# A graph layer's edge phase: eight edge slots filled at once, steps taken from eight stretches in turn, four slots of gathered rows, one-hots in pairs

## The edit

- There are eight slots of edge features instead of five, placed where the staging area of the later weights lies too, and all eight are loaded right behind x. Before, two were loaded once the indices were there and three once xn was stored. The load of W1 and W2 now waits for the edge slots that it overwrites.
- The step taken at position i * 8 + r is i + 5 r: eight stretches of five steps side by side, instead of steps in order.
- Gathered rows have four slots instead of five.
- A one-hot instruction builds two of a unit's four one-hots instead of one, into two buffers that steps use in turn. Semaphores count halves of a unit instead of quarters.
- The first step is added, made positive and multiplied by itself before VectorE adds the second; from then on VectorE adds one step ahead of the one-hots.
- The small product that marks a step's end has one column of f16 weights instead of 128 columns of f32. 14 more products of filler run ahead of the phase.
- x is loaded and normalised in groups of 2, 4 and 4 tiles instead of 3, 3, 3 and 1; ScalarE scales seven tiles and VectorE three, instead of four and six.

```diff
--- before.py
+++ after.py
...
@@ -37,11 +37,12 @@
     NFULL = E // STEP
     TAILP = E - NFULL * STEP
     NSTEP = NFULL + 1
-    RING = 5
+    RING = 8
+    XRING = 4
     HALVES = 2
     HJ = J // HALVES
     ROUNDS = NSTEP // RING
-    assert NSTEP % RING == 0 and 0 < TAILP <= P
+    assert NSTEP % RING == 0 and RING % XRING == 0 and 0 < TAILP <= P
     CAP = 352
     SUBS = [(0, P), (P, P), (2 * P, CAP - 2 * P)]
     NSUB = len(SUBS)
@@ -57,7 +58,9 @@
              for m in range(KD - 1)]
     TURNED = (3, 4, 7, 2)
     NOWHERE = 2048
-    GROUPS = [(0, 3), (3, 6), (6, 9), (9, NT)]
+    GROUPS = [(0, 2), (2, 6), (6, NT)]
+    SCALED_DVE = (5, NT - 2, NT - 1)
+    STORES = len(GROUPS) + 1
     HALF = NT // 2
     GUC, DC = 4, 2
     PARTW = GUC + DC
@@ -108,8 +111,8 @@
         raw = at("raw", O_RAW, [SRING, PIECE])
         u32 = raw[:, 2, 0:2 * BANK].rearrange("p (r n) -> p r n", r=2)
 
-        ea = at("ea", O_G, [RING, J, D])
-        xg = at("xg", O_G + 40 * KB, [RING, J, D])
+        ea = at("ea", O_RAW, [RING, J, D])
+        xg = at("xg", O_G + 40 * KB, [XRING, J, D])
 
         hT_h, hT_l = (at(f"hT_{c}", O_G + i * 20 * KB, [KD, NP], F32R) for i, c in enumerate("hl"))
         uT_h, uT_l = (at(f"uT_{c}", O_G + (40 + 16 * i) * KB, [2, KD, BANK], F32R) for i, c in enumerate("hl"))
@@ -138,7 +141,7 @@
         before = sb("before", [P, P], F16)
         ones = sb("ones", [P, P], F16)
         node = sb("node", [P, NP], F16)
-        onehot = sb("onehot", [P, J, P])
+        onehot = at("onehot", O_G + 72 * KB, [2, J, P])
         tok_i = sb("tok_i", [P, NT], I32)
         tok = sb("tok", [P, NT])
...
         s_tr, s_trh, s_trl = sems("s_tr s_trh s_trl")
@@ -246,10 +249,16 @@
             return n if isinstance(n, int) else nc.s_assert_within(
                 n, 0, CHUNK, skip_runtime_bounds_check_because="at most CHUNK chunks")
 
+        def step(i, r):
+
+            return i + r * ROUNDS
+
         def normed(engine, g, b):
 
-            engine.wait_ge(s_xna, g + 1)
-            engine.wait_ge(s_xnv, b - (g + 1))
+            scaled = sum(c < b for c in SCALED_DVE)
+            engine.wait_ge(s_xna, b - scaled)
+            if scaled:
+                engine.wait_ge(s_xnv, scaled)
 
 
         @block.sync
@@ -258,28 +267,23 @@
                 if b < NT:
                     sp.dma_start(x_sb[:, a:b, :], xrows(x, a, b)).then_inc(s_xin[g], 16)
                 else:
+                    sp.dma_start(x_sb[:, a:b - 1, :], xrows(x, a, b - 1)).then_inc(s_xin[g], 16)
                     sp.wait_ge(s_padx, 1)
                     sp.dma_start(x_sb[0:LASTN, NT - 1, :], x[(NT - 1) * P:N, :]).then_inc(s_xin[g], 16)
-            sp.wait_ge(s_ids, 64)
-
             def load_edges(g, r):
                 sp.dma_start(ea[:, r, :, :],
                              edge_attr[bass.ds(g * STEP, STEP), :].rearrange("(p j) d -> p j d", j=J)
                              ).then_inc(s_ea[r], 16)
 
-            AHEAD = 2
             for r in range(RING):
-                if r == AHEAD:
-                    sp.wait_ge(s_xnd, 16 * len(GROUPS))
-                load_edges(r, r)
+                load_edges(step(0, r), r)
             with sp.Fori(1, ROUNDS - 1) as i:
                 for r in range(RING):
-                    g = i * RING + r
-                    sp.wait_ge(s_step, g - RING + 1)
-                    load_edges(g, r)
+                    sp.wait_ge(s_step, i * RING - RING + (r + 1))
+                    load_edges(step(i, r), r)
             for r in range(RING):
-                g = NSTEP - RING + r
-                sp.wait_ge(s_step, g - RING + 1)
+                g = step(ROUNDS - 1, r)
+                sp.wait_ge(s_step, NSTEP - 2 * RING + (r + 1))
                 if g < NFULL:
                     load_edges(g, r)
...
                 else:
@@ -287,6 +291,7 @@
 
 
             for i, w in enumerate((W1, W2)):
+                sp.wait_ge(s_step, NSTEP - RING + (i + 1))
                 sp.dma_start(raw[:, i, :].rearrange("p (k d) -> p k d", k=KD), w.rearrange("(k p) d -> p k d", p=P)
                              ).then_inc(s_w12[i], 16)
...
 
@@ -352,21 +357,23 @@
 
 
 
-            def gathers(g, parts=P, width=J):
+            def gathers(g, r, parts=P, width=J):
                 for j in range(width):
-                    pool.indirect_dma_start(xg[0:parts, g % RING, j, :], None, xn_dram[:, :],
+                    pool.indirect_dma_start(xg[0:parts, r % XRING, j, :], None, xn_dram[:, :],
                                             bass.IndirectOffsetOnAxis(ap=srcT[0:parts, g, j:j + 1], axis=0)
-                                            ).then_inc(s_xg[g % RING], 16)
+                                            ).then_inc(s_xg[r % XRING], 16)
 
             pool.wait_ge(s_idx, 1)
-            pool.wait_ge(s_xnd, 16 * len(GROUPS))
-            for g in range(NSTEP):
-                if g >= RING:
-                    pool.wait_ge(s_xgp, (g - RING + 1) * HALVES)
-                if g < NFULL:
-                    gathers(g)
-                else:
-                    gathers(g, TAILP, 1)
+            pool.wait_ge(s_xnd, 16 * STORES)
+            for i in range(ROUNDS):
+                for r in range(RING):
+                    g = step(i, r)
+                    if i * RING + r >= XRING:
+                        pool.wait_ge(s_xgp, (i * RING + r + 1 - XRING) * HALVES)
+                    if g < NFULL:
+                        gathers(g, r)
+                    else:
+                        gathers(g, r, TAILP, 1)
 
...
@@ -433,19 +440,30 @@
             for t, v in enumerate((b1, b2, gamma, beta)):
                 act.dma_start(vecs[t * KD:(t + 1) * KD, :], v.rearrange("(k p) -> k p", p=P)).then_inc(s_vec, 16)
             act.dma_start(rw[:, :], router_w[:, :]).then_inc(s_vec, 16)
-            for g, (a, b) in enumerate(GROUPS):
+            def roots(g):
+                a, b = GROUPS[g]
                 act.wait_ge(s_var, g + 1)
                 act.activation(rstd[:, a:b], mv[:, a:b, 1], ACT.Sqrt).then_inc(s_std, 1)
+
+            roots(0)
+            for g, (a, b) in enumerate(GROUPS):
                 act.wait_ge(s_shift, g + 1)
-                act.activation(xn[:, a, :], x_sb[:, a, :], ACT.Identity, bias=shift[:, a:a + 1],
-                               scale=rstd[:, a:a + 1]).then_inc(s_xna, 1)
+                for c in range(a, b):
+                    if c not in SCALED_DVE:
+                        act.activation(xn[:, c, :], x_sb[:, c, :], ACT.Identity, bias=shift[:, c:c + 1],
+                                       scale=rstd[:, c:c + 1]).then_inc(s_xna, 1)
+                if g == 1:
+                    roots(2)
                 normed(act, g, b)
                 if b < NT:
                     act.dma_start(xrows(xn_dram, a, b), xn[:, a:b, :]).then_inc(s_xnd, 16)
                 else:
+                    act.dma_start(xrows(xn_dram, a, b - 1), xn[:, a:b - 1, :]).then_inc(s_xnd, 16)
                     act.dma_start(xn_dram[(NT - 1) * P:N, :], xn[0:LASTN, NT - 1, :]).then_inc(s_xnd, 16)
-
-            act.wait_ge(s_xnd, 16 * len(GROUPS))
+                if g == 0:
+                    roots(1)
+
+            act.wait_ge(s_xnd, 16 * STORES)
...
                 for c in range(a, b):
@@ -453,12 +471,12 @@
                     act.copy(xnT[:, c, :, :], ps[:, 2 + c % 2, :].rearrange("p (k n) -> p k n", k=KD)
                              ).then_inc(s_xntc, 1)
             def to_psum(r, g, count, width=J):
-                act.wait_ge(s_xg[r], count * 16 * J - 16 * (J - width))
+                act.wait_ge(s_xg[r % XRING], count * 16 * J - 16 * (J - width))
                 for h in range(HALVES if width == J else 1):
                     n = min(HJ, width)
                     if not isinstance(g, int) or g:
                         act.wait_ge(s_sum, g * HALVES - (HALVES - 1) + h)
-                    act.copy(ps[:, 4 + h * HJ:4 + h * HJ + n, :], xg[:, r, h * HJ:h * HJ + n, :]
+                    act.copy(ps[:, 4 + h * HJ:4 + h * HJ + n, :], xg[:, r % XRING, h * HJ:h * HJ + n, :]
                              ).then_inc(s_xgp, HALVES if width < J else 1)
 
             def relu(r, count, width=J):
@@ -467,14 +485,16 @@
 
             act.wait_ge(s_turned, 1)
             to_psum(0, 0, 1)
+            relu(0, 1)
+            to_psum(1, 1, 1)
             with act.Fori(0, ROUNDS - 1) as i:
                 for r in range(RING):
-                    to_psum((r + 1) % RING, i * RING + (r + 1), i + 1 + (r + 1) // RING)
-                    relu(r, i * RING + (r + 1))
-            for r in range(RING):
+                    to_psum((r + 2) % RING, i * RING + (r + 2), i * (RING // XRING) + 1 + (r + 2) // XRING)
+                    relu((r + 1) % RING, i * RING + (r + 2))
+            for r in range(1, RING):
                 g = NSTEP - RING + r
                 if g + 1 < NSTEP:
-                    to_psum((r + 1) % RING, g + 1, ROUNDS, J if g + 1 < NFULL else 1)
```

(91 more changed lines are left out.)

## What the kernel has to compute

```python
xn = layernorm(x)                            # x: 1250 x 512, f32
msg = relu(xn[src] + edge_attr)              # 20000 x 512
agg = segment_sum(msg, dst, 1250)            # dst is sorted
h = xn + relu((xn + agg) @ W1 + b1) @ W2 + b2
x = x + batchnorm(h) * gamma + beta
x = x + moe(layernorm(x))                    # 8 experts, top 2, f32
```

## Baseline

| | us |
|---|---|
| median of 3 runs (lowest to highest) | 777.25 (774.57 to 777.75) |
| the profiled execution's own time | 776.03 |
| its span in the trace | 774.0 |
| TensorE busy | 692.0 |
| VectorE busy | 468.6 |
| ScalarE busy | 358.5 |
| GpSimd busy | 252.9 |

### One profiled run, no edit

The page is one execution under the profiler, slowest core; times in us unless marked ns, Lnnn a source line. Parts: engine busy times, 40 slices in busy tenths (PEclk is TensorE's granted clock), DMA queues, the critical chain, the costliest instruction groups (busy, mean ns, idle before and its releaser), DMA issues.

```text
span 774.0 us, 11882 instructions
## 1 busy us (share of the span) xinstructions
PE 692.0 (89%) x3331; PEld 538.6 (70%) x3332; DVE 468.6 (61%) x801; ACT 358.5 (46%) x406; POOL 252.9 (33%) x242
## 2 busy tenths in 40 slices
PE   0565899899999899994999999999999999999994
PEld 0432444344444788782897998989989899898993
DVE  7485969778887444768765654536555365554420
ACT  2485867778675341461362543425424254242410
POOL 1577777777730000000402504115042150421301
PEclk9979989999999899985999999999999999999998
DMA  8989999999992013063656734637346373462100
GB/s 293 354 261 403 400 402 405 402 401 404 403 389 103 1 55 107 4 224 109 220 186 215 242 110 168 210 135 243 108 159 219 135 246 109 149 227 81 43 1 34
DMA packets 72592, 161.80 MB, mean 209 GB/s; under 512 B 6361, under 2 KB 39145, under 8 KB 67576
## 3 DMA queue, kind: packets, MB, share of 16 engines
q1 hardware_dynamic: 51808, 98.52, 35.9%
q0 software_dynamic: 17888, 57.63, 20.3%
q10 hardware_dynamic: 2872, 5.37, 2.0%
HBM read 148.63 MB, written 13.51 MB: 209 GB/s over the span
## 4 chain that ended last, share of the span: by engine, by line
PE 68%; POOL 9%; DVE 8%; issue 6%; DMA 4%; ACT 2%; DVEq 2%; ACTq 0%; POOLq 0%
PE ps L1077 18%; PE ps L1081 17%; PE ps L1079 17%; PE ps L1125 11%; POOL xg L357 9%; PE ps L1071 3%; DMA xg<-xn_rows,srcT 2%; DVE stats L642 1%; PE ps L1220 1%; DVEq L729 1%; DVE onehot L734 1%; DVE gu_l L864 1%; DMA x_sb<-in_x_dram 1%; DVE dn_l L864 1%; DMA xn_rows<-xn 1%
## 5 line engine op out<-in xcount | busy, mean ns | idle before, releaser
L1125 PE MATMUL ps<-ea,onehot 128*128 128x512 f32 (+1 forms) x386 | 185.0, 629 | 32.5 <-DVE onehot L734 32.1
L357 POOL DMA_INDIRECT xg<-xn_rows,srcT x157 | 149.9, 955 | 69.6 <-issue 46.6
L1077 PE MATMUL ps<-rT_h,gu_h 128*128 128x352 f32 x512 | 165.3, 323 | 0.5 <-DVE rT_l L949 0.5
L1081 PE MATMUL ps<-rT_h,gu_l 128*128 128x352 f32 x512 | 165.6, 323 | 0.0
L1079 PE MATMUL ps<-rT_l,gu_h 128*128 128x352 f32 x512 | 164.8, 322 | 0.0
L1125 PEld LDWEIGHTS ps<-ea,onehot 128*128 128x128 f32 (+1 forms) x386 | 73.5, 199 | 113.6 <-issue 102.3
L398 POOL DMA_INDIRECT out_dram<-y_sb,target x24 | 25.7, 1072 | 284.2 <-DVE y_sb L966 281.2
L710 DVE TENSOR_TENSOR ea<-ea,ps 128x1024 f32<-128x1024 f32 (+1 forms) x79 | 92.2, 1208 | 25.4 <-ACT ps L461 25.4
L461 ACT COPY ps<-xg 128x1024 f32<-128x1024 f32 (+1 forms) x79 | 77.7, 1005 | 60.7 <-DMA xg<-xn_rows,srcT 31.7
L1077 PEld LDWEIGHTS ps<-rT_h,gu_h 128*128 128x128 f32 x512 | 96.2, 188 | 1.5 <-DVE rT_l L949 1.0
L1081 PEld LDWEIGHTS ps<-rT_h,gu_l 128*128 128x128 f32 x512 | 97.1, 190 | 0.0
(11 more groups left out here) (189 smaller groups left out, 856.8 us busy)
## 6 DMA issues: line engine op xcount, KB each, us to landing
ea<-in_edge_attr_dram SPq DMA_DIRECT2D x39, 1024.0 KB, 8.0
raw<-in_L_ffn_w_gate_dram SPq DMA_DIRECT2D x32, 512.0 KB, 3.8
raw<-in_L_ffn_w_up_dram SPq DMA_DIRECT2D x32, 512.0 KB, 5.4
raw<-in_L_ffn_w_down_dram SPq DMA_DIRECT2D x32, 512.0 KB, 4.3
xg<-xn_rows,srcT POOLq DMA_INDIRECT x157, 8.3
x_sb<-in_x_dram SPq DMA_DIRECT2D x3, 768.0 KB, 6.8
xn_rows<-xn ACTq DMA_DIRECT2D x3, 768.0 KB
out_dram<-x_sb SPq DMA_DIRECT2D x1, 2304.0 KB
```

Source lines behind the costliest of these rows:

```text
L357: pool.indirect_dma_start(xg[0:parts, g % RING, j, :], None, xn_dram[:, :], bass.IndirectOffsetOnAxis(ap=srcT[0:parts, g, j:j + 1], axis=0 ...
L1077: pe.matmul(o, lh, rh, start=first, stop=False, skip_group_check=True)
L1081: ins = pe.matmul(o, ll, rh, start=False, stop=last, skip_group_check=True)
L1125: pe.matmul(acc, onehot[0:parts, j, :], ea[0:parts, r, j, :], start=(j == 0), stop=(j == width - 1)).then_inc(s_seg, J // width)
```

## Expected

The gathers were to bound the edge phase: start at 28 us, 196 us of issue, some 8 to landing, 7 of work, perhaps 2 added. It ends near 240 us, 12 to 13 sooner: 764 us, range 755 to 774.

## Measured

The edit cost 1.6% of the run time.

The kernel after takes 789.29 us (median of 4 runs, 786.76 to 791.71) against 776.84 us (median of 4 runs of the kernel before, 774.57 to 777.75). The ratio is 1.0164, 95% interval 1.0142 to 1.0186: 12.5 us slower, where 12 to 13 us faster was forecast.

What follows compares the result with a forecast made beforehand.

Steps and rivals of the forecast that it cites:

- the phase's end sets the kernel's end: Edge phase: VectorE's last add, at 252.77 us before, gates about 521 us of untouched work; it would come 12 to 13 us sooner.
- 2 us of reserve: Edge phase: perhaps 2 us added for four slots of gathered rows instead of five and gaps at a lower granted clock.
- The start of the gathers: Ahead of the edge phase: first gather at 28 us instead of 25.5, with xn's stores at half of about 400 GB/s.
- the 4.3 us in which the last store landed before: Store of xn before the change: issued at 20.26 us, landed 4.3 us later, taken as beside 2 MB of edges.
- four slots would be enough for a small loss: Gathered rows in the edge phase: four slots instead of five, with lower-clock gaps, add perhaps 2 us.
- taking steps from eight stretches in turn spreads the nine two-product steps: Edge phase: interleaving spreads the nine steps needing two full products, so TensorE follows the gathers at 4.5 us a step.
- the 12 us forecast from it: Edge phase: its end comes near 240 us, 12 to 13 us sooner than the 252.77 us before.
- The arithmetic of the mean: Edge phase: 1.23 products of 3.68 us make 4.5 us a step on TensorE, below 5.0 us of gathers.
- the 196 forecast: Gathers in the edge phase: 156 intervals of 1.26 us, 196 us from first to last, at GpSimd's own pace.
- The last stretch behind the last gather: End of the edge phase: some 8 us to landing, then some 7 us for copy, add, relu and a product.
- paired one-hots, two buffers and the small step product take gaps away: Edge phase: paired, double-buffered one-hots and the one-column step product remove small gaps; no separate size given.
- The forecast's strongest way to slower: Edge phase: each of nine two-product steps delays gathers 2.4 us, 21 us in all, plus late start: 784 us; slower 0.07.

## Afterwards

### Why the prediction was wrong

The main cause: the eight edge loads are issued right behind x, and their 8 MB share the DMA engines with the stores of xn, on which every gather waits, and take most of the bytes. The last store landed 20.57 us after its issue instead of 4.30 us, so the first gather started at 39.5 us instead of 25.5, and the phase, as long as before (226.0 and 227.3 us), ended 12.8 us later. With six of the eight loads held until xn was stored and nothing else changed, the first gather started at 23.6 us and the kernel took 772.96 us, ratio to before 0.9951, instead of 789.29 us. The kernel before with its five loads issued at once, and nothing else, started gathering 6.5 us later and took 6.2 us more.

Step by step:

- That the phase's end sets the kernel's end was right. The medians differ by 12.5 us and the last adds by 12.8 us. The phase was forecast to end near 240 us and ended at 265.5 us: the gathers started 11.5 us later than forecast, took 9.7 us longer, and the work behind the last one took 5.3 us more; 2 us of reserve stood against that.
- The start of the gathers was the step that failed most. It was forecast at 28 us, with the stores getting half of the DMA engines' rate; it came at 39.5 us. The terms were known (8 MB of loads, 2.5 MB of stores), and the split was wrong: from 20 to 30 us the edge queue moved 452 packets and 3.30 MB, the store queue 447 packets and 0.92 MB. The queues moved one packet for one, and an edge packet carried 3.6 times the bytes of a store's. With the first edge loads cut to 2 KB rows, which also spread their issue over 28 us, the stores got 1.68 of 3.24 MB from 20 to 28 us and the first gather started at 31.4 us. The forecast also took the 4.3 us in which the last store landed before as a landing beside 2 MB of edges. Those had landed: from 20 to 24 us of that trace the edge queue moved one packet and the stores 765.
- That four slots would be enough for a small loss was right only for some orders. With four slots and steps in order the gathers waited 1.3 us in all, against 0.9 us with five before; in the order of the change they waited 10.7 us. What five slots would have made of that order was not run.
- That taking steps from eight stretches in turn spreads the nine two-product steps was wrong, and the 12 us forecast from it did not come. The arithmetic of the mean (4.5 us a step against 5.0 us of gathers) was right, the spacing was never worked out. In the traces the two-product steps stand at positions 5, 6, 7, 12, 18, 19, 23, 29, 30 of 39; in order no two of them are neighbours. TensorE fell behind at the clusters, and at the pairs 18, 19 and 29, 30 the four slots were full: the gathers waited 10.7 us, 10.4 of them there, and took 205.7 us instead of the 196 forecast. The three in a row at 5, 6, 7 cost them no wait of more than 0.30 us. TensorE in turn trailed the last gather by 20.3 us instead of 30.8 before, so the end moved by 1.3 us only. In another order of the same stretches, with no two neighbours and six loads held, the waits were 1.0 us, the gathers took 198.9 us, the phase 220.2 us and the kernel 768.88 us, ratio 0.9879. With the same loads held and the change's own order these were 12.0, 207.5, 227.8 and 772.96 us, ratio 0.9951. Part of the difference is the clock: ahead of the pairs TensorE stood idle some 4 us for late rows and then ran at half clock, and its products were busy 184.4 us with the pairs and 179.7 without. How much each is worth is not parted.
- The last stretch behind the last gather was mis-sized: 15 us were forecast (8 to landing, 7 for copy, add, relu and product), and 21.3 us were measured even in that best order (222.9 to 244.2 us), where TensorE still has its last six steps to do back to back.
- That paired one-hots, two buffers and the small step product take gaps away is not borne out. The idle time ahead of the products was 28.4 us instead of 32.5 in the kernel after, but there the order differs too. With steps in order, six loads held and these in place it was 32.9 us, and the phase took 229.5 us, not less than before (227.3).
- The forecast's strongest way to slower, 784 us, had both ingredients, a late start and gathers held back by two-product steps. It put 2.5 us on the first and 21 us on the second; measured were 14.0 and 9.8. It had every two-product step hold the gathers back, where only those in pairs did, so its size came near for the wrong reason.

### What to carry to other kernels

Loads that are only needed later go behind the stores that everything waits for, or are kept few while those run: a free queue is no free bandwidth, and loads in rows of 8 KB took 3.6 times the bytes of stores in rows of 2 KB, as the queues moved packet for packet. When heavy steps are to be spread, list their positions in the new order; a stride through the data can put neighbours together that the natural order kept apart. A mean rate below the limit is not enough for a ring of four slots if heavy steps come in a row, and a gap in TensorE's work has a second price: the work behind it ran at half clock here.

### What was not expected of the hardware

- Two queues with work on the same DMA engines moved the same number of packets, 452 and 447 in 10 us, and so 3.30 against 0.92 MB. When the loads' packets were cut to 2 KB it was 855 against 850 in 8 us, 1.55 against 1.68 MB, near to equal in bytes.
- GpSimd's pace for indirect gathers was 0.95 us and 0.30 us of issue each, whether the DMA engines moved 196 GB/s (40 to 60 us in the kernel after) or 399 GB/s (80 to 100 us).
- In the edge phase, with six loads held and the change's order, TensorE stood idle for 4.1 us and the granted clock was 0.50 in the 3 us behind that; eight records of products took 6.02 us there and 3.70 us at full clock.
- In the router's section the granted clock fell to 0.50 in a stretch in which TensorE was busy 6.00 of 6.00 us, and some 4 us sooner behind the last add in one kernel than in another that runs the same code there. The traces show no reason.
